# A seventh of the edge filters made during the narrow attention, and a second copy of the attributes for the first product

### Which function is being tuned?

```python
# third layer of the graph attention (heads = 1, width 128), for every edge
out_i, out_j = xw[etype, dst], xw[etype, src]
alpha = _segment_softmax(leaky_relu(out_i @ Q + out_j @ K, 0.2), dst, n)
h = relu(segment_sum(out_j * alpha, dst, n) + b)
# then the continuous filters: 50,000 edges, attributes of 50, D = 256
h1 = h @ aw_W + aw_b
ssp = lambda x: softplus(x) - log(2)
Wf = ssp(ssp(edge_attr @ m1_W + m1_b) @ m2_W + m2_b)
C = 0.5 * (cos(edge_weight * (pi / 10)) + 1.0)
agg = segment_sum(h1[src] * (Wf * C[:, None]), dst, n)
out = ssp(agg @ o1_W + o1_b) @ o2_W + o2_b
```

### What does the change do?

Three things change. Of the 106 quads of the filter stage, every seventh (15 in all) has its filters computed in the narrow attention, as 30 pairs of steps, one pair a block, and stored; the filter stage loads them. The attributes are loaded twice, to partitions 0 to 49 and 64 to 113, with `m1` split likewise, so that the two halves of the first product use different rows of the array; the ring of gathered rows goes from four quads to seven, that of the 0/1 matrices from two to seven. The second of the paired tests in all three attentions and in the filter stage becomes an else. The loops of the narrow attention take six blocks instead of three in one turn.

```diff
+LAP = 7
+STORED = 3
+PAIRS = STEPS // (LAP * HF) * 2
+PEEL = 6
...
+def filter_load(nc, sp, fl, dr, keep, i, c):
+    if pair_runs(i, c):
+        if c >= 3:
+            sp.wait_ge(fl["hid"], i * PEEL + c - 2)
+        first = i * (PEEL // 2 * LAP * HF) + c // 2 * (LAP * HF) + STORED * HF + c % 2 * 2
+        for j in range(2):
+            tile = sp.value_load(keep["etile"][0:1, bass.ds(first + j, 1)], min_val=0, max_val=ET - 1)
+            sp.dma_start(fl["ea"][0:50, c % 3, j * P:(j + 1) * P], dr["ea_t"][:, bass.ds(tile * P, P)]).then_inc(fl["e_in"][c % 3], 16)
+def filter_products(nc, pe, fl, i, c):
+    mm, P2 = nc.tensor.matmul, 2 * P
+    if pair_runs(i, c):
+        pe.wait_ge(fl["e_in"][c % 3], i * (32 * PEEL // 3) + 32 * (c // 3 + 1))
+        if c >= 2:
+            pe.wait_ge(fl["h1_made"], i * PEEL + c - 1)
+        for o in range(2):
+            last = mm(fl["psh"][c % 2][:, o * P2:(o + 1) * P2], fl["m1"][0:51, 128 * o:128 * o + 128], fl["ea"][0:51, c % 3, :],
+                      start=True, stop=True)
+        last.then_inc(fl["hid"], 1)
+    u = c - 2
+    if pair_runs(i, u):
+        pe.wait_ge(fl["h1_made"], i * PEEL + u + 1)
+        if u >= 1:
+            pe.wait_ge(fl["f2_made"], i * PEEL + u)
+        for j in range(2):
+            for b in range(2):
+                last = mm(fl["psf"][0:P, j * D:(j + 1) * D], fl["h1"][u % 2][:, b * P2 + j * P:b * P2 + j * P + P], fl["m2"][:, b, :],
+                          start=(b == 0), stop=(b == 1))
+        last.then_inc(fl["filt"], 1)
+def filter_logs(nc, act, fl, i, c):
+    parts = []
+    u = c - 1
+    if pair_runs(i, u):
+        act.wait_ge(fl["hid"], i * PEEL + u + 1)
+        parts.append((fl["psh"][u % 2][:, 0:4 * P], fl["lgh"][u % 2], fl["log1"]))
+    u = c - 4
+    if pair_runs(i, u):
+        act.wait_ge(fl["f2_made"], i * PEEL + u + 1)
+        parts.append((fl["f2"][u % FRING][:], fl["lgf"][u % 2], fl["log2"]))
+    if not parts:
+        return
+    for x, lg, _ in parts:
+        nc.scalar.activation(lg[:], x, ACT.Abs)
+    act.drain()
+    for _, lg, _ in parts:
+        nc.scalar.activation(lg[:], lg[:], ACT.Exp, scale=-1.0)
+    act.drain()
+    for _, lg, made in parts:
+        nc.scalar.activation(lg[:], lg[:], ACT.Ln, scale=0.5, bias=fl["half"][0:lg.shape[0], :]).then_inc(made, 1)
+def filter_sides(nc, dve, fl, i, c):
+    vec = nc.vector
+    u = c - 2
+    if pair_runs(i, u):
+        dve.wait_ge(fl["log1"], i * PEEL + u + 1)
+        if u >= 2:
+            dve.wait_ge(fl["filt"], i * PEEL + u - 1)
+        vec.scalar_tensor_tensor(fl["h1"][u % 2][:], fl["psh"][u % 2][:, 0:4 * P], 0.0, fl["lgh"][u % 2][:], ALU.max,
+                                 ALU.add).then_inc(fl["h1_made"], 1)
+    u = c - 3
+    if pair_runs(i, u):
+        dve.wait_ge(fl["filt"], i * PEEL + u + 1)
+        if u >= FRING:
+            dve.wait_ge(fl["out"][u % FRING], i * (16 * PEEL // FRING) + 16 * (u // FRING))
+        vec.tensor_tensor(fl["f2"][u % FRING][:].rearrange("p (j f) -> p j f", j=2), fl["psf"][0:P, :].rearrange("p (j f) -> p j f", j=2),
+                          fl["mb"][:].unsqueeze(1).broadcast_to([P, 2, D]), ALU.add).then_inc(fl["f2_made"], 1)
+    u = c - 5
+    if pair_runs(i, u):
+        dve.wait_ge(fl["log2"], i * PEEL + u + 1)
+        here = fl["f2"][u % FRING][:]
+        vec.scalar_tensor_tensor(here, here, 0.0, fl["lgf"][u % 2][:], ALU.max, ALU.add).then_inc(fl["f_made"], 1)
...
+            def block_with_filters(s, q, i, c, last=False):
+                filter_load(nc, sp, fl, dr, keep, i, c)
...
+            def block_with_filters(s, q, i, c, last=False):
+                scale(s, q)
+                if not last:
+                    weights(s + 1)
+                filter_logs(nc, act, fl, i, c)
+
...
                     with pe.If(tiles[p] < NT):
                         sums(s, q, p, True)
-                    with pe.If(tiles[p] > NT - 1):
+                    with pe.Else():
...
+                if filters is not None:
+                    filter_products(nc, pe, fl, filters[0], filters[1])
...
-                with dve.If(firsts[p] > NT - 1):
+                with dve.Else():
...
                 add_part(s, 1, firsts)
                 if ahead:
                     shift(s + 1, nxt)
+                if filters is not None:
+                    filter_sides(nc, dve, fl, filters[0], filters[1])
                 if ahead > 1:
...
-    LAP = 4
     QUADS = STEPS // HF
-    LOOPS = (QUADS - 6) // LAP
+    MADE = LAP - 1
+    LOOPS = QUADS // LAP - 1
+    TOTAL = QUADS - QUADS // LAP
+    MS = [0, 1, 0, 1, 0, 1, 2]
     gx = mem.sb("gx", [P, LAP, HF, D])
-    ea = mem.sb("ea", [64, 2, HF, P])
-    m1, m2, mb = mem.sb("m1", [64, D]), mem.sb("m2", [128, 2, D]), mem.sb("mb", [P, D])
+    ea = mem.sb("ea", [128, 2, HF, P])
+    m1, m2, mb = mem.sb("m1", [128, 128]), mem.sb("m2", [128, 2, D]), mem.sb("mb", [P, D])
...
-    f2, lg2, ms = ([mem.sb(f"{n}{q}", [P, HF, D]) for q in range(2)] for n in ("f2", "lg2", "ms"))
-    sel = mem.sb("sel", [P, 2, HF, P])
+    f2, lg2 = ([mem.sb(f"{n}{q}", [P, HF, D]) for q in range(2)] for n in ("f2", "lg2"))
+    ms = [mem.sb(f"ms{q}", [P, HF, D]) for q in range(3)]
+    wf = mem.sb("wf", [P, HF, D])
+    sel = mem.sb("sel", [P, LAP, HF, P])
...
+            for o in range(2):
+                cols = slice(128 * o, 128 * o + 128)
+                sp.dma_start(m1[64 * o:64 * o + 50, :], dr["L2_gnn_m1_W"][:, cols]).then_inc(landed, 16)
+                sp.dma_start(m1[64 * o + 50:64 * o + 51, :], dr["L2_gnn_m1_b"].rearrange("(o c) -> o c", o=1)[:, cols]).then_inc(landed, 16)
...
-            def load(i, r):
-                if runs(i, r):
-                    if later(i, r, 2):
-                        sp.wait_ge(hid, i * LAP + r - 1)
+            def load(i, k):
+                if computed(i, k):
+                    _, tiles = nc.values_load_multi_w_load_instructions(
+                        keep["etile"][0:1, bass.ds((i * LAP + place(k)) * HF, HF)], engines=(mybir.EngineType.SP,), min_val=0,
+                        max_val=ET - 1, skip_runtime_bounds_check_because="edge tiles are made on chip within 0 and ET - 1")
+                    if later(i, k, 2):
+                        sp.wait_ge(hid, i * MADE + k - 1)
                     for j in range(HF):
-                        tile = sp.value_load(keep["etile"][0:1, bass.ds((i * LAP + r) * HF + j, 1)], min_val=0, max_val=ET - 1)
-                        sp.dma_start(ea[0:50, r % 2, j, :], dr["ea_t"][:, bass.ds(tile * P, P)]).then_inc(e_in[r % 2], 16)
+                        for o in range(2):
+                            sp.dma_start(ea[64 * o:64 * o + 50, k % 2, j, :], dr["ea_t"][:, bass.ds(tiles[j] * P, P)]).then_inc(e_in[k % 2], 16)
             def load_hots(i, r):
                 if runs(i, r):
-                    if later(i, r, 2):
-                        sp.wait_ge(summed, i * LAP + r - 1)
-                    sp.dma_start(sel[:, r % 2].rearrange("p j n -> p (j n)"), dr["hots"][:, bass.ds((i * LAP + r) * (HF * P), HF * P)]).then_inc(
-                        hot_in[r % 2], 16)
+                    if not isinstance(i, int) or i * LAP + r >= LAP:
+                        sp.wait_ge(summed, i * LAP + r - LAP + 1)
+                    sp.dma_start(sel[:, r % LAP].rearrange("p j n -> p (j n)"), dr["hots"][:, bass.ds((i * LAP + r) * (HF * P), HF * P)]).then_inc(
+                        hot_in[r % LAP], 16)
+            def load_made(i):
+                if runs(i, STORED):
+                    if not isinstance(i, int) or i:
+                        sp.wait_ge(ms_made, i * LAP + STORED + 1 - LAP)
+                    sp.dma_start(wf[:].rearrange("p j f -> p (j f)"), dr["wf"][:, bass.ds(i * (HF * D), HF * D)]).then_inc(w_in, 16)
             def lap(i, count):
-                for r in range(count):
-                    load(i, r + 5)
-                    load_hots(i, r + 2)
+                for r, k in made_in(count):
+                    if r == STORED:
+                        load_made(i + 1)
+                    else:
+                        load(i, k + 5)
+                    load_hots(i, r + LAP)
...
-                        last = mm(ps1[r % 2][:, o, 0:C4], m1[0:51, 128 * o:128 * o + 128],
-                                  ea[0:51, r % 2].rearrange("p j e -> p (j e)"), start=True, stop=True)
+                        last = mm(ps1[k % 2][:, o, 0:C4], m1[64 * o:64 * o + 51, :],
+                                  ea[64 * o:64 * o + 51, k % 2].rearrange("p j e -> p (j e)"), start=True, stop=True)
...
             def products(i, r):
                 if runs(i, r):
-                    dve.wait_ge(log2_made, i * LAP + r + 1)
-                    vec.scalar_tensor_tensor(f2[r % 2][:], f2[r % 2][:], 0.0, lg2[r % 2][:], ALU.max, ALU.add)
-                    dve.drain()
-                    dve.wait_ge(x_in[r % LAP], i * (16 * HF) + (r // LAP + 1) * (16 * HF))
```

(206 more changed lines are left out.)

26 lines of the change are left out of this document (18 added, 8 removed).

### Where does the old version spend its time?

The page is one execution under the profiler, slowest core; times in us unless marked ns, Lnnn a source line. Parts: engine busy times, 40 slices in busy tenths (PEclk is TensorE's granted clock), DMA queues, the critical chain, the costliest instruction groups (busy, mean ns, idle before and its releaser), DMA issues. The chain is left out here.

```text
span 5981.2 us, 75465 instructions
## 1 busy us (share of the span) xinstructions
PE 4017.4 (67%) x17120; PEld 2952.3 (49%) x17121; DVE 3013.1 (50%) x6900; ACT 1976.6 (33%) x4675; POOL 3626.0 (61%) x2851
## 2 busy tenths in 40 slices
PE   5599932497677778777777634444499999745553
PEld 5488821253455555355555523333367767533332
DVE  6566636621555552255555434444467777533334
ACT  0022200000555551066555112211088888300000
POOL 0244412076877753587774688885677777478884
PEclk6699965698788888888888755555799999865655
DMA  0000001333665543466553323332344444243332
GB/s 7 23 11 12 11 21 31 99 83 63 178 167 159 155 113 91 106 175 171 153 157 91 78 72 84 81 83 78 81 115 119 120 120 119 74 105 84 84 85 73
DMA packets 510833, 558.34 MB, mean 93 GB/s; under 512 B 302100, under 2 KB 394239, under 8 KB 510285
## 3 DMA queue, kind: packets, MB, share of 16 engines
q0 software_dynamic: 349600, 362.07, 24.5%
q1 hardware_dynamic: 157688, 186.99, 10.8%
q10 hardware_dynamic: 3250, 6.40, 0.4%
HBM read 460.15 MB, written 92.22 MB: 92 GB/s over the span
## 5 line engine op out<-in xcount | busy, mean ns | idle before, releaser
L1259 POOL DMA_INDIRECT sum_gx_sb<-scratch_xw,keep_k_row_step_sb x1272 | 1605.0, 1262 | 462.0 <-issue 354.3
L1372 PE MATMUL sum_a_ps<-sum_gx_sb,sum_sel_sb 125*125 125x258 f32 (+1 forms) x4320 | 1211.9, 444 | 542.7 <-ACT sum_gx_sb L1308 220.4
L1372 PEld LDWEIGHTS sum_a_ps<-sum_gx_sb,sum_sel_sb 125*125 125x125 f32 x4320 | 935.4, 242 | 733.5 <-issue 514.1
L1308 ACT ACTIVATE sum_gx_sb<-sum_gx_sb,sum_wt_sb 125x129 f32<-125x129 f32 x3312 | 982.0, 390 | 550.8 <-DVE sum_wt_sb L1501 531.2
L2497 POOL DMA_INDIRECT filter_gx_sb<-scratch_h,keep_k_src_step_sb x424 | 584.4, 1378 | 194.3 <-issue 97.8
L1168 POOL DMA_INDIRECT scratch_grouped<-keep_k_value_sb,keep_k_place_sb x400 | 483.0, 1207 | 269.5 <-issue 134.6
L2968 POOL DMA_INDIRECT source_gx_sb<-scratch_h,source_grouped_sb x424 | 523.1, 1234 | 140.0 <-issue 121.0
L2980 PE MATMUL source_s_ps<-source_gx_sb,source_sel_sb 125*125 125x257 f32 x848 | 364.9, 605 | 310.1 <-DMA source_gx_sb<-scratch_h,source_grouped_sb 310.1
L2980 PEld LDWEIGHTS source_s_ps<-source_gx_sb,source_sel_sb 125*125 125x125 f32 x848 | 242.4, 299 | 432.9 <-issue 153.2
L2554 PE MATMUL filter_ps<-filter_m_sb,filter_h_sb 128*125 128x256 f32 x1696 | 386.7, 381 | 1.6 <-DVE filter_h_sb L2624 1.5
L3007 DVE TENSOR_TENSOR keep_agg_sb<-source_s_ps,keep_agg_sb 125x257 f32 x424 | 181.0, 427 | 382.3 <-PE source_s_ps L2980 370.9
(11 more groups left out here) (515 smaller groups left out, 6869.6 us busy)
## 6 DMA issues: line engine op xcount, KB each, us to landing
scratch_hots<-sum_cuts_sb SPq DMA_DIRECT2D x108, 244.1 KB
filter_sel_sb<-scratch_hots SPq DMA_DIRECT2D x106, 244.1 KB
sum_gx_sb<-scratch_xw,keep_k_row_step_sb POOLq DMA_INDIRECT x1272
scratch_xw<-gate_xsb_sb SPq DMA_DIRECT2D x50, 253.9 KB
scratch_xw<-attend_xsb_sb SPq DMA_DIRECT2D x25, 507.8 KB
filter_ea_sb<-in_ea_t SPq DMA_DIRECT2D x424, 24.4 KB
filter_gx_sb<-scratch_h,keep_k_src_step_sb POOLq DMA_INDIRECT x424
source_gx_sb<-scratch_h,source_grouped_sb POOLq DMA_INDIRECT x424
```

What stands on the lines that cost most here:

```text
L1259: nc.gpsimd.indirect_dma_start(out=gx[:, q, j, :], out_offset=None, in_=table, in_offset=bass.IndirectOffsetOnAxis(ap=keep["row_step"][:, ...
L1308: last = nc.scalar.activation(here, here, ACT.Copy, scale=wt[q][:, h, j:j + 1])
L1372: last = mm(psa[b][0:P, half, 0:BF], sel[:, 0, p, j, :], gx[:, q, at, half * BF:(half + 1) * BF], **flags)
```

### How long did it take before?

| | |
|---|---|
| median of 3 runs | 5981.1 us (5980.46 to 5985.14) |
| the profiled execution's own time | 5983.02 us |
| its span | 5981.2 us |
| mean granted clock of TensorE | 0.771 |
| busy, PE / PEld / DVE / ACT / POOL | 67% / 49% / 50% / 33% / 61% |

### Faster or slower?

The kernel needs nearly the same time, 0.39% less.

| | before | after |
|---|---|---|
| median (6 runs each) | 5983.12 us (5980.46 to 5988.1) | 5961.36 us (5954.87 to 5965.49) |
| ratio | | 0.9961 (95% interval 0.9948 to 0.9974) |
| span of the profiled execution | 5981.2 us | 5963.7 us |

The account below looks back on a forecast made before the run. The prediction took TensorE to bound the filter stage, with the gathers next, and the gathers to bound the narrow attention. Its sum was 5981 - 70 + 20 - 8 = 5923 us, 8 times in 10 between 5880 and 5970 us.

Parts of the forecast that it names:

- TensorE sets the pace of the filter stage, and a loaded quad spares it 5.5 us.: Filter stage: TensorE never idles at 7.22 us a quad; fifteen of 106 quads loaded cut its demand by about 83 us.
- The gathers come next, so the stage ends 70 us shorter, whether or not the halves overlap.: Filter stage: 424 gathers of 1.61 us need 684 us and become the next bound, so the stage shortens by 70 us.
- the 72 us of waits: Filter stage: GpSimd's 72.2 us of waiting for the products, taken as about all the time that can be gained.
- Whether or not the halves overlap: Filter stage: overlapping halves of the first product would cut TensorE's demand further, but the 70 us gain stays the same.
- The narrow attention loses 20 us.: Narrow attention: the wait for gathered rows absorbs most added work; blocks without slack and later scaling cost 0.7 us a block.
- If and else spare 8 us.: All three attentions: one comparison a part is spared; no profile row prices it, 8 us allowed.
- The way to the other side: Narrow attention: 30 blocks lose 3 us each; filter stage: attribute loads slow gathers; about 6010 us; slower by over 0.2%: 0.10.

### Why was the prediction right in its direction and wrong in its size?

**The main cause.** In the filter stage the attributes for TensorE's first product come late once in every seven quads. The 500 KB load of stored filters is issued ahead of them in the same queue, and behind a stored quad TensorE reaches them sooner: they were issued 5.8 us before TensorE needed them, and landed after 9.2. This costs about 54 us in the filter stage: with that load cut to 8 of 1024 columns the stage took 702.2 us instead of 756.4 and the kernel 5899.0 us instead of 5961.4; with the whole load and the attributes issued one quad earlier, into a third buffer, it took 702.1 us and the kernel 5898.6 us. So of some 80 us that the whole change could bring over the kernel before (5978.9 us on the same chip), it brought 22. Whether the 500 KB delay the attributes by their place in the queue or by the DMA engines' time that they take, no run tells apart.

**Direction and range.** I forecast 5923 us, between 5880 and 5970. The measured 5961.4 us lies in the range, near its upper end, and the kernel is faster; but the forecast gain was 58 us and the measured one 22, so the size was wrong.

**"TensorE sets the pace of the filter stage, and a loaded quad spares it 5.5 us."** TensorE never idled there before. The saving on it is real: in the changed kernel TensorE is busy 405.6 of 450 us in mid-stage where it had been busy for all of them.

**"The gathers come next, so the stage ends 70 us shorter, whether or not the halves overlap."** This is the step that failed; the stage ended 40.8 us shorter. I let the bound pass straight from TensorE to the gathers and priced no load on SyncE's queue, though the change doubles the attribute loads there, puts 500 KB among them and leaves their two buffers. The bound passed to the attributes' landing: TensorE waited 33.4 us for them in 500 us of the stage. The gathers bound the stage only where the stored filters are loaded and the attributes are in time as well: with three buffers GpSimd waited 3.0 us for products in 450 us where it had waited 51.5 us before, and the stage was 95 us shorter than before. That is more than my 70 us, since I had counted the 72 us of waits of a 650 us window as if it were the stage (in the whole of it they were 90.4 us) and had not counted the end: after the last gather the stage ran on for 26.8 us before, and for 12.5 us with three buffers.

"Whether or not the halves overlap" was wrong too. They do, and this is the larger part of the gain: two copies alone brought 64 us, the stored filters alone nothing (5980.2 us against 5978.9), and on top of the copies with attributes in time the stored filters bring 16 us more (5898.6 against 5914.6).

The Trainium skill, "DMA: Bandwidth & Descriptors", section "Queues, rings and completion order", states that each DMA engine takes a ring's descriptors in ring order. The runs are in line with it: with 500 KB ahead of them the attributes were used 9.2 us after their issue began, and with 4 KB in its place 5.9 us. They do not prove it, as fewer bytes on the same DMA engines could shorten the landing too.

**"The narrow attention loses 20 us."** It lost 16.3 us, and the reason given fits: the three VectorE passes (680 ns each, 2.0 us a block) filled the wait for gathered rows, which fell from 67.8 to 23.5 us in 450 us. That only blocks without slack grew is argued, not shown. The three other kernels with stored filters lost 9 to 11 us there.

**"If and else spare 8 us."** They spared nothing that shows: the two wide attentions, in which nothing else changed, took 761.5 and 763.0 us before and 761.8 and 763.0 us after.

**The way to the other side** was named in half: longer blocks in the narrow attention, and gathers in the filter stage slowed by the attribute loads. The gathers were not slowed, their mean fell from 1384 to 1276 ns (mid-stage windows of 650 and 500 us). What the loads delayed was the attributes' landing. Why the gathers' mean fell stays open.

### What carries over to other kernels?

When work is taken from the engine that bounds a stage and replaced by a load, look at which queue the load joins, what stands behind it and how many buffers that has: a transfer that is small against the stage (500 KB a lap) can make short loads behind it late. Issuing the short loads one quad earlier, at the price of one more buffer, was a full cure here. Look too at what the issuing engine waits for just ahead of the late load: here it was not the load's own buffer, free for 8.4 us, but a sum that another load waited for. Price the two halves of a combined change by themselves; here one gave three times the whole, and the other nothing. An item that is cheap for the bounding engine also shortens the time that the next load has to land, so the margin has to be read right behind it and not in the mean.

### What did the runs show of the hardware that was not expected?

A wait of TensorE can cost more than its length. Windows of the changed kernel around the wait that ended at 4707.28 us (length, TensorE's busy time, granted clock, DMA share, GB/s):

```profile
4696.00:4704.00 8.00, 7.56 (x32) 1.00 0.62 183
4704.00:4708.00 4.00, 0.72 (x4) 1.00 0.68 180
4708.00:4712.00 4.00, 4.00 (x11) 0.57 0.48 122
4712.00:4720.00 8.00, 8.00 (x37) 1.00 0.56 144
```

After 3.38 us of idling the granted clock fell from 1.00 (2.4 GHz) to 0.57 over the next 4 us, which is mostly the lower level of 1.2 GHz, and eight matmuls of the sums took 3.56 us instead of 1.99: another 1.6 us lost. Of the ten waits for attributes from 4500 to 4950 us, eight (2.48 to 4.23 us) were followed by sums of 2.88 to 3.77 us; behind the other two (1.79 and 2.58 us) they took 1.99 us as ever. With the attributes in time and the load cut short the granted clock stayed at 1.00 over 450 us, where the changed kernel had 0.96.

The other way round, work added to a half idle TensorE made its own work faster: in the narrow attention the granted clock rose from 0.50 to 0.62 over 450 us, and a matmul of the sums took 350 ns instead of 441.
